# Graph attention: VectorE and ScalarE loop over one chunk, with the ring half taken from a register

### Which function is being tuned?

```python
feat = xl[src] + xr[dst]
feat = jnp.where(feat >= 0, feat, NEG_SLOPE * feat)
logits = jnp.einsum('ehc,hc->eh', feat, att)
seg_max = jax.ops.segment_max(logits, dst, num_segments=n)
ex = jnp.exp(logits - seg_max[dst])
seg_sum = jax.ops.segment_sum(ex, dst, num_segments=n)
alpha = ex / (seg_sum[dst] + 1e-16)
msg = alpha[:, :, None] * xl[src]
out = jax.ops.segment_sum(msg, dst, num_segments=n)
```

### Which lines change?

VectorE and ScalarE loop over one chunk (26 passes, not 13). The half of the ring that a chunk uses is then no constant: it is read from a small table of parities into a register at the start of a pass. Softmax buffers (logits, gates, PSUM) become single. Block numbers of the accumulator are read four at a time, and the biases of ScalarE's 32 tile operations are copied into a fixed buffer once a chunk. VectorE's order in a unit becomes settle, messages, logits, accumulation; parts of the softmax stand at other units (VectorE 0, 2, 4, 5 and not 0, 1, 3, 4; TensorE 0, 2, 4, 5, 6 and not 0, 1, 3, 4, 5), and the lags grow by one or two units. TensorE, GpSimd and SyncE keep their loops over two chunks.

```diff
+                nc.vector.tensor_copy(k.parity[:, :], ints[0:1, 2 * P:2 * P + NCH + 3])
...
-    LEAD = 6
-    MSG = 22
-    SUM = 24
-    ADD = 25
+    LEAD = 5
+    MSG = 23
+    SUM = 26
+    ADD = 27
...
-        lg = sb("a_lg", [P, 2, 2, H, T])
+        lg = sb("a_lg", [P, 2, H, T])
+        near_rel = sb("a_near_rel", [P, T])
...
-        sm_ps = pb("a_sm_ps", [P, 2, 512])
+        sm_ps = pb("a_sm_ps", [P, 512])
...
+        def steps_alone(engine, step):
+
+            step(0)
+            step(1)
+            with engine.Fori(0, NCH - 3) as r:
+                step(r + 2)
+            step(NCH - 1)
+            step(NCH)
+            step(NCH + 1)
...
+        def ring_half(engine, c):
+
+            return nc.values_load_multi_w_load_instructions(k.parity[:, bass.ds(c, 2)], engines=[engine], min_val=0, max_val=1)[1]
...
                 def near_edges(c, j, some):
 
-                    wait_past(act, hot_e_ready, c * QUADS + j)
+                    if some[0] == 0:
+                        wait_past(act, hot_e_ready, c * QUADS + j)
+                    if j == 0 and some[0] == 0:
+                        nc.scalar.copy(near_rel[:, :], k.neg_rel[:, bass.ds(c * T, T)]).then_inc(staged, 1)
+                        act.wait_ge(staged, c + 1)
                     for u in some:
                         nc.scalar.activation(far_e[:, u, :], k.iota_row[:, :], ACT.Abs,
-                                             bias=k.neg_rel[:, bass.ds(c * T + (j * QT + u), 1)]).then_inc(far_e_ready, 1)
+                                             bias=near_rel[:, j * QT + u:j * QT + u + 1]).then_inc(far_e_ready, 1)
...
-                def logits_of(c, p, h):
+                def logits_of(c, h):
                     dve.wait_ge(settled, c * NU + (h + 1))
-                    nc.vector.tensor_reduce(lg[:, p, 0, :, 2 * h:2 * h + 2].rearrange("p h t -> p t h"),
+                    if h == 0:
+                        wait_past(dve, rows_done, c)
+                    nc.vector.tensor_reduce(lg[:, 0, :, 2 * h:2 * h + 2].rearrange("p h t -> p t h"),
...
-                def step(c, p):
+                def step(c):
+                    if isinstance(c, int):
+                        halves = [xl_e[:, (c + b) % 2 * T:(c + b) % 2 * T + T, :] for b in range(2)]
+                    else:
+                        halves = [xl_e.rearrange("p (s t) w -> p s t w", s=2)[:, bass.ds(s, 1)].rearrange("p o t w -> p (o t) w")
+                                  for s in ring_half(mybir.EngineType.DVE, c)]
+                    blocks = []
                     for h in range(NU):
                         if has_logits(c):
                             settle(c, h)
-                        sums = behind(c, p, h, ADD)
+                        if softmax_in(c) and h in (4, 5):
+                            softmax(c - 1, h - 2)
+                        msgs = behind(c, h, MSG)
+                        if msgs:
+                            messages(msgs[0], halves[msgs[1] % 2], msgs[2])
+                        if has_logits(c):
+                            logits_of(c, h)
+                        sums = behind(c, h, ADD)
                         if sums:
-                            add_up(*sums)
-                        if has_logits(c):
-                            logits_of(c, p, h)
-                        if softmax_in(c) and h == 3:
-                            softmax(c - 1, 1 - p, 2)
-                        msgs = behind(c, p, h, MSG)
-                        if msgs:
-                            messages(*msgs)
-                        if softmax_in(c) and h in (0, 1, 4):
-                            softmax(c - 1, 1 - p, {0: 0, 1: 1, 4: 3}[h])
-
-                steps(dve, step)
+                            if not blocks:
+                                ahead = min(4, NU - h, NU - sums[2])
+                                blocks = list(load_blocks(nc, k, mybir.EngineType.DVE, sums[0] * NU + sums[2], ahead))
+                            add_up(sums[0], sums[2], blocks.pop(0), not has_logits(c))
+                        if softmax_in(c) and h in (0, 2):
+                            softmax(c - 1, h // 2)
+
+                steps_alone(dve, step)
...
                     for h in range(NU):
                         if has_logits(c):
                             logits_of(c, p, h)
-                        if softmax_in(c) and h in (0, 3, 4, 5):
-                            softmax(c - 1, 1 - p, {0: 0, 3: 2, 4: 3, 5: 4}[h])
-                        sums = behind(c, p, h, SUM)
+                        if softmax_in(c) and h in (0, 2, 4, 5, 6):
+                            softmax(c - 1, (0, 2, 4, 5, 6).index(h))
+                        sums = behind(c, h, SUM)
                         if sums:
-                            sums_of(*sums)
-                        if softmax_in(c) and h == 1:
-                            softmax(c - 1, 1 - p, 1)
+                            sums_of(sums[0], (p + sums[1]) % 2, sums[2])
```

More of the change, by code:

```diff
@@ L621, in attend @@
         expo = sb("a_expo", [P, 2, P])
-        gate = sb("a_gate", [1, 2, GATES], BF16)
+        gate = sb("a_gate", [1, GATES], BF16)
         carry = sb("a_carry", [1, H])
@@ L643, in attend @@
         rel_in = [sem(f"a_rel_in{q}") for q in range(2)]
-        gate_in = [sem(f"a_gate_in{q}") for q in range(2)]
+        gate_in, staged = sem("a_gate_in"), sem("a_staged")
         f_done, settled, lg_ready, own_ready = sem("a_f_s"), sem("a_settled"), sem("a_lg_s"), sem("a_own_s")
@@ L668, in softmax_in, with behind @@
             return not isinstance(c, int) or 1 <= c <= NCH
-        def behind(c, p, h, lag):
+        def behind(c, h, lag):
             b = max(0, -((h - lag) // NU))
@@ L674, in behind @@
                 return None
-            return c - b, (p + b) % 2, h - lag + b * NU
+            return c - b, b, h - lag + b * NU
+        def ring_half(engine, c):
+            return nc.values_load_multi_w_load_instructions(k.parity[:, bass.ds(c, 2)], engines=[engine], min_val=0, max_val=1)[1]
         with nc.Block() as block:
@@ L711, in loads @@
                 def loads(c, p):
-                    if not isinstance(c, int) or c >= 2:
-                        sp.wait_ge(soft, (c - 2) * SOFT + 12)
-                    sp.dma_start(gate[:, p], k.gate_rows[bass.ds(c, 1), :]).then_inc(gate_in[p], 16)
                     for j in range(QUADS):
+                        if j == QUADS // 2:
+                            if not isinstance(c, int) or c >= 1:
+                                sp.wait_ge(soft, (c - 1) * SOFT + 12)
+                            sp.dma_start(gate[:, :], k.gate_rows[bass.ds(c, 1), :]).then_inc(gate_in, 16)
                         wait_past(sp, far_n_ready, c * QUADS + (j - 1))
@@ L736, in _, with indices @@
             def _(act):
-                def indices(c, p):
-                    nc.scalar.copy(idx[:, p, :], k.src_e[:, bass.ds(c * T, T)]).then_inc(idx_ready, 1)
+                def indices(c, half):
+                    nc.scalar.copy(idx[:, half, :], k.src_e[:, bass.ds(c * T, T)]).then_inc(idx_ready, 1)
                 def near_nodes(c, j):
@@ L765, in hot_edges, with own_logits @@
                                          bias=k.one[:, 0:1]).then_inc(hot_e_ready, 1)
-                def own_logits(c, p, h):
+                def own_logits(c, h):
                     act.wait_ge(settled, c * NU + (h + 1))
-                    nc.scalar.copy(lg[:, p, 1, :, 2 * h:2 * h + 2].rearrange("p h t -> p t h"),
+                    if h == 0:
+                        wait_past(act, rows_done, c)
+                    nc.scalar.copy(lg[:, 1, :, 2 * h:2 * h + 2].rearrange("p h t -> p t h"),
@@ L770, in own_logits @@
                                    f_ps[:, h % 2, :, XW:XRW]).then_inc(own_ready, 1)
[L772 to L802, removed]
@@ L804, in step, with take_rows, side_masks @@
-                def step(c, p):
+                def take_rows(c):
+                    act.wait_ge(rows_done, c)
+                    nc.scalar.copy(lgr[:, :, :], sm_ps[:, 0:EX].rearrange("p (a e) -> p a e", a=2)).then_inc(rows_taken, 1)
+                def side_masks(c):
+                    for i in range(2):
+                        nc.scalar.activation(side[:, i], rel_r[:, bass.ds(c - 1, 1), :].rearrange("p o e -> p (o e)"),
+                                             ACT.Abs, scale=-1.0, bias=ends[:, i, bass.ds(c - 1, 1)]).then_inc(sides, 1)
+                    act.wait_ge(sides, 3 * c - 1)
+                    nc.scalar.activation(side[:, :, :], side[:, :, :], ACT.Copy, scale=-NEG).then_inc(sides_ready, 1)
@@ new lines, in begin_mask, with exponents @@
+                def begin_mask(c):
+                    act.wait_ge(soft, (c - 1) * SOFT + 2)
+                    nc.scalar.activation(begin[:, :], cut[:, 0:P], ACT.Copy, scale=-1.0 / NEG).then_inc(sides, 1)
+                    act.wait_ge(sides, 3 * c)
```

(112 more changed lines are left out.)

### What did one profiled run look like?

One profiled execution on the slowest core, in us unless ns is written; L12 is line 12 of the kernel. 1 busy time (PEld: TensorE's weight loads), 2 busy tenths in 40 slices (PEclk: granted clock), 3 DMA queues, 4 the chain that ended last, 5 costly groups with the idle time before them and its releaser, 6 DMA issues. The chain is left out here.

```text
span 2639.8 us, 50275 instructions
## 1 busy us (share of the span) xinstructions
PE 2210.6 (84%) x9474; PEld 1703.8 (65%) x9475; DVE 1795.4 (68%) x3834; ACT 1198.5 (45%) x3049; POOL 1270.9 (48%) x1259
## 2 busy tenths in 40 slices
PE   1968999999999999999999999459576499999970
PEld 0756777777777777777777777248476266666640
DVE  6646888888888888888888888964654244444434
ACT  0434666666666666656666566334432122222210
POOL 2347756656666666566666662730067322222210
PEclk9989999999999999999999999669555699999995
DMA  5467655555555555555555552550423211111119
GB/s 154 165 194 191 167 146 158 151 146 156 154 149 154 150 152 153 148 159 147 151 161 144 148 162 67 156 182 0 145 73 87 79 58 58 59 57 57 58 41 284
DMA packets 267479, 344.51 MB, mean 131 GB/s; under 512 B 57549, under 2 KB 221897, under 8 KB 267297
## 3 DMA queue, kind: packets, MB, share of 16 engines
q1 hardware_dynamic: 182073, 170.56, 22.2%
q0 software_dynamic: 62944, 152.32, 21.3%
q10 hardware_dynamic: 22280, 20.01, 2.4%
HBM read 288.01 MB, written 55.72 MB: 130 GB/s over the span
## 5 line engine op out<-in xcount | busy, mean ns | idle before, releaser
L687 POOL DMA_INDIRECT ring<-xl_rows,a_idx x928 | 915.4, 986 | 515.0 <-issue 303.4
L981 PE MATMUL a_f_ps<-a_xr_w,a_hot_n 128*128 128x268 f32 x1856 | 588.7, 400 | 28.0 <-ACT a_hot_n L750 26.7
L983 PE MATMUL a_f_ps<-ring,ident 128*128 128x264 f32 x1856 | 575.5, 392 | 0.0
L994 PE MATMUL a_o_ps<-ring,a_hot_e 128*128 128x264 f32 x1856 | 509.4, 399 | 17.5 <-DVE acc L883 15.6
L981 PEld LDWEIGHTS a_f_ps<-a_xr_w,a_hot_n 128*128 128x128 f32 x1856 | 354.6, 194 | 103.8 <-issue 35.4
L858 DVE SCALAR_TENSOR_TENSOR a_pos<-a_f_ps,att_ext 128x528 f32<-128x528 f32 x464 | 326.1, 703 | 128.5 <-PE a_f_ps L983 87.6
L994 PEld LDWEIGHTS a_o_ps<-ring,a_hot_e 128*128 128x128 f32 x1856 | 338.8, 193 | 108.2 <-issue 32.5
L983 PEld LDWEIGHTS a_f_ps<-ring,ident 128*128 128x128 f32 x1856 | 360.2, 194 | 69.6
L863 DVE TENSOR_REDUCE a_lg<-a_pos 128x8 f32<-128x528 f32 x464 | 322.5, 695 | 0.9
L769 ACT COPY a_lg<-a_f_ps 128x8 f32<-128x8 f32 x464 | 80.1, 173 | 526.6 <-DVE a_pos L858 525.2
L757 ACT ACTIVATE a_far_e<-iota_row,neg_rel 128x128 f32<-128x128 f32 x928 | 317.5, 390 | 0.3
(11 more groups left out here) (293 smaller groups left out, 2404.9 us busy)
## 6 DMA issues: line engine op xcount, KB each, us to landing
a_xr_w<-xr_rows SPq DMA_DIRECT2D x464, 134.0 KB
a_rel_bc<-rel_rows SPq DMA_DIRECT2D x232, 128.0 KB
ring<-xl_rows,a_idx POOLq DMA_INDIRECT x928
ring<-disp_rows SPq DMA_DIRECT2D x106, 128.5 KB, 2.0
ring<-moe_rows SPq DMA_DIRECT2D x10, 1120.0 KB
we<-in_L_ffn_W_dram SPq DMA_DIRECT2D x16, 512.0 KB, 9.7
xr_rows<-xr_sb SPq DMA_DIRECT2D x50, 134.0 KB, 1.9
xl_rows<-xl_sb SPq DMA_DIRECT2D x50, 132.0 KB, 1.8
```

Source lines behind the costliest of these rows:

```text
L687: nc.gpsimd.indirect_dma_start(xl_e[:, p * T + 2 * h + u, :], None, k.xl_rows, bass.IndirectOffsetOnAxis(ap=idx[:, p, 2 * h + u:2 * h + u ...
L981: nc.tensor.matmul(f_ps[:, g, u, 0:XRW], hot_n[:, j % 2, 2 * g + u, :], xr_w[:, h % XR, :], start=True, stop=False)
L983: last = nc.tensor.matmul(f_ps[:, g, u, 0:XW], k.ident[:, :], xl_e[:, p * T + 2 * h + u, :], start=False, stop=True)
L994: last = nc.tensor.matmul(o_ps[:, hh % 2, 0:XW], hot_e[:, j % 2, 2 * g + u, :], xl_e[:, pp * T + 2 * hh + u, :], start=(u == 0), stop=(u = ...
```

### How long did it take before?

| | |
|---|---|
| median of 3 runs | 2642.93 us (2637.41 to 2642.94) |
| profiled execution | 2641.57 us, span 2639.8 us |
| TensorE (PE) busy | 2210.6 us, 84% of the span |
| VectorE (DVE) busy | 1795.4 us, 68% |
| ScalarE (ACT) busy | 1198.5 us, 45% |
| GpSimd (POOL) busy | 1270.9 us, 48% |
| from 1000 to 1600 us, within the attention | PE 572.20, DVE 502.88, ACT 373.31, POOL 378.97 us of 600; granted TensorE clock 0.98 |

### What happened to the run time?

Slower: a run takes 3.2% more time than it did.

| | before | after |
|---|---|---|
| median | 2640.04 us (2637.41 to 2642.94, 8 runs) | 2724.67 us (2721.87 to 2729.61, 8 runs) |
| ratio after / before, 95% interval | | 1.0322 [1.0311, 1.0333] |
| profiled execution | as above | 2723.22 us, span 2721.4 us |

The account below looks back on a forecast made before the run. The prediction took TensorE to bound the time where the change acts, with its waits for VectorE still to be won. Its terms, -43 - 15 + 16 + 8 = -34 us, gave 2608 us, with a range of 2555 to 2655 us.

Parts of the forecast that it names:

- the read of four block numbers at once: VectorE's register reads ahead of accumulations (34.0 us over 120): that wait shrinks and VectorE catches up sooner; no term given.
- ScalarE has room: On ScalarE: said to have room under the change, with no size and no term in the sum.
- The jump back: VectorE's loop, 26 passes and not 13: a pass costs TensorE about 1.2 us in the sums, about 16 us more.
- reading the ring half: VectorE's register read picking the ring half, once more in each pass: about 0.3 us each, some 8 us more.
- The wait at the softmax transposes: TensorE's two transposes starting the softmax's second part wait 36.6 us over 24 chunks; one unit later it should nearly vanish.
- 43 + 15 us: Gains on TensorE: about 43 us from the transposes' wait, about 15 us from fewer slow matmuls in the unit behind.
- The way named as the strongest to the other side: Accumulation last in VectorE's unit passes loop ends to TensorE, about 3 us in 26 chunks, slow matmuls behind: about 2670 us.

### Why was the prediction wrong?

The prediction was 2608 us, 34 us faster; measured were 2724.67 us, 85 us slower (ratio 1.0322 [1.0311, 1.0333]).

**The main cause is the read of four block numbers at once, which the prediction gave no term and took for a help.** With one number read at each accumulation and all else of the change kept, the kernel took 2622.12 us, 102.6 us less. With only the grouped read put into the old kernel, it took 2756.16 us, 116 us more. The prediction saw 0.3 us of idle time ahead of each accumulation and reasoned that fewer reads mean fewer such times. But that 0.3 us is only the part of a read that sticks out behind the instruction still running. Where read and accumulation stand directly behind the settle (VectorE's first operation of a unit), the accumulation starts 0.6 us after the settle with no read between them and about 1.0 us after it with a read of one (0.71 us of settle, 0.28 us idle). With a read of four, in the changed kernel with the accumulation put back to second place, it started 2.48 us after it (1022.57 to 1025.05 us), so each further number adds about 0.5 us (an estimate from these: 1.5 us / 3). The trace shows where this goes: the load into registers takes 0.31 us for one number and 0.97 us for four, 0.22 us more for each, and the rest is register instructions that follow for every number. In the changed kernel with one number read at each accumulation, the read is hidden wholly by the two instructions ahead of it: VectorE's idle time there was 3.1 us in 1200 us. A read of four left up to 1.27 us open, VectorE stood 71.1 us there, and TensorE's sums waited 93.8 us in 1200 us, against 12.8 us with single reads. Sixteen short reads a chunk are free, the long ones are not: with single reads VectorE waits 0.4 us or more for TensorE ahead of three settles in four, and can lose that much in a unit, but not a microsecond at once.

The Trainium skill, "Runtime: NRT & Kernel Launch", section "Instruction fetch mechanics", gives some 200 ns for each register that is loaded from HBM. These reads are from SBUF: their load alone, at 0.22 us for each further number, comes near it, but with the register instructions a number costs about 0.5 us here, and the measurement decides.

**"ScalarE has room", said without a number, missed an order.** The changed kernel makes the side masks ahead of a one-hot matrix that TensorE needs within that unit. ScalarE is busy 694.5 of 1200 us, so it has room on average, but in that unit the masks (1.03 us) hold the matrix back: TensorE waited 1.9 us a chunk for it. With the masks behind it the time fell to 2696.76 us, 27.9 us less, and that wait to 1.0 us a chunk; the cause of what is left stays open; with single reads and the masks behind the matrix together to 2591.02 us, 133.7 us less, which is 48 us below the old kernel.

**The jump back was priced as a cost of 16 us for 13 more passes; passes of one chunk are in truth a gain of 44 us.** The prediction took VectorE's 2.43 us at the head of a pass for the price of any jump, and so charged 13 more jumps. It was the price of a jump in a long body. With single reads and the later masks, passes of two chunks took 2635.35 us and passes of one 2591.02 us; packets on the instruction queue were 166 and 31. The 44.3 us are 3.4 us for each of 13 passes of two chunks. Between the branch and the first instruction behind it lay 3.5 us on VectorE and 3.1 us on ScalarE with the long body, and 0.3 us on each with the short one; in the old kernel, whose body is long too, it was 3.7 us on VectorE (975.7 to 979.4 us). Part of the 44.3 us is TensorE's clock: behind its wait of 3.25 us at a long pass the granted clock was 0.50, with short passes it stayed at 1.00; the two parts were not taken apart. The Trainium skill says, in the section named above, that a jump whose target lies outside the small window of instructions that an engine holds forces a fetch from memory; packets and times here agree. The prediction's other price in that sum, 0.3 us for reading the ring half (8 us in all), was too low: in the changed kernel the first settle of a chunk still started 0.76 us after TensorE's matmuls had ended, with the read standing ahead of it (its load alone took 0.53 us).

**The wait at the softmax transposes did vanish, as forecast (36.6 us before, none after), but was no gain of 43 + 15 us by itself.** In the old kernel it was 2.3 us in the chunks at the head of a pass and 0.9 us in the others. With the transposes one unit later, single reads, the later masks and passes of two chunks, the kernel took 2635.35 us, only 4 us below the old one. The wait at the head came from VectorE's late start there, and with the late start still present it moved to the next instruction that needs VectorE, the sums: 43.6 us in 36 waits, up to 3.6 us.

**The way named as the strongest to the other side, the accumulation last in the unit, which was to pass each loop end on to TensorE, had the right sign and a wrong cause.** With the accumulation left last and single reads, the kernel took 2622.12 us; with the accumulation put back to second place and the grouped reads kept, the kernel took 2727.66 us, no less than the changed kernel.

The account: +103 us for grouped reads, +28 us for the side masks, +3 us for both together, -48 us for the rest: +86 us, measured +85 us. Of the -48 us, 44 us are the shorter loop body, by the run with passes of two chunks. What each of the single buffers, the shifted lags and the order has of the other 4 us was not taken apart.

### What carries over to other kernels?

Idle time ahead of an instruction that follows a register read shows only what of the read is not covered by the work handed over before it; ask how long the whole read is before batching reads, and keep them as short as what covers them. A wait at the head of a loop should be compared with the instruction queue's packets: where they fall to a fraction with a shorter body (166 to 31 here), the wait can shrink (3.5 to 0.3 us behind the branch) although the jumps double. Moving the instruction that waits wins only as much as the lateness behind the wait goes away.

### What was unexpected of the hardware?

A read of four numbers into VectorE's registers kept the next instruction back to about 2.5 us from the start of the one before the read (2.48 us with the accumulation put back to second place), a read of one to about 1.0 us. Loads of four took 0.97 us, but 0.36 us where they began with the first unit of a chunk; what decides it was not tried. The stand at the head of a two-chunk pass can be recorded as a wait for another engine: 4.36 us were put down to TensorE, while the branch and the next instruction of VectorE lay 3.5 us apart. That kernel's page has 166 instruction packets, and 31 with passes of one chunk.
